# Row-maximum scores in two 64-row halves, earlier transposes of the maxima, and a near band zeroed by VectorE

**Profiler page.** How to read it: one execution, slowest core, us unless ns; L and a number is a source line. 1 busy time by engine, 2 the same in 40 slices (tenths; PEclk the granted TensorE clock), 3 DMA queues, 4 the chain that set the end, 5 groups by cost and what they waited for, 6 DMA issues and landing times.

```text
span 768.9 us, 13307 instructions
## 1 busy us (share of the span) xinstructions
PE 639.2 (83%) x3953; PEld 287.4 (37%) x3957; DVE 496.5 (65%) x976; ACT 378.7 (49%) x708; POOL 479.8 (62%) x425
## 2 busy tenths in 40 slices
PE   4239788889788995999799979997899879888997
PEld 2127332333233432343234323432343334332466
DVE  5417699778989889675567656666666657741111
ACT  3124255555544653465455555565456545547521
POOL 3326073985597465965598459955994599357800
PEclk9655599999978997899899998999899989979999
DMA  5392134016600463017500660066006600501011
GB/s 165 112 295 98 59 85 156 30 44 187 198 28 32 106 212 106 3 37 221 175 20 33 197 198 26 32 195 196 31 32 188 185 37 32 159 25 56 29 55 55
DMA packets 39758, 79.34 MB, mean 103 GB/s; under 512 B 3467, under 2 KB 22827, under 8 KB 39726
## 3 DMA queue, kind: packets, MB, share of 16 engines
q1 hardware_dynamic: 25550, 54.64, 22.5%
q10 hardware_dynamic: 14176, 24.30, 10.3%
HBM read 63.62 MB, written 14.75 MB: 102 GB/s over the span
## 4 chain that ended last, share of the span: by engine, by line
PE 43%; DMA 6%; DVE 4%; issue 4%; ACT 2%; ACTq 1%; DVEq 0%
PE pv_bank L459 11%; PE st_bank L445 8%; PE s_bank L432 8%; DMA Q<-cT 6%; PE st_bank L447 2%; PE s_bank L434 2%; DVE neg_limits L1074 2%; ACT PT L740 2%; PE m L404 2%; PE m L467 1%; PE m L410 1%; PE pv_bank L655 1%; PE m L655 1%; PE st_bank L640 1%; PE s_bank L640 1%
## 5 line engine op out<-in xcount | busy, mean ns | idle before, releaser
L1074 DVE TENSOR_REDUCE neg_limits<-s_bank 128x1 f32<-128x512 f32 x512 | 339.2, 683 | 173.9 <-PE s_bank L434 172.1
L740 ACT ACTIVATE PT<-st_bank 128x512 f32<-128x512 f32 x512 | 292.1, 598 | 229.5 <-PE st_bank L447 224.6
L445 PE MATMUL st_bank<-Q,K 74*128 74x512 bf16 x512 | 203.8, 400 | 46.2 <-DMA Q<-cT 31.9
L432 PE MATMUL s_bank<-K,Q 74*128 74x512 bf16 x512 | 209.6, 412 | 36.9 <-DVE neg_limits L1074 22.9
L459 PE MATMUL pv_bank<-PT,vaug 128*9 128x512 f32 x1024 | 143.4, 634 | 3.5 <-ACT PT L740 0.9
L869 POOL TENSOR_TENSOR qk_prod<-k_near,nat 128x1152 f32<-128x1152 f32 x32 | 84.7, 2648 | 79.8 <-DMA k_near<-k_rows 79.8
L432 PEld LDWEIGHTS s_bank<-K,Q 74*128 74x128 bf16 x512 | 53.7, 105 | 204.1 <-DVE neg_limits L1074 94.1
L434 PE MATMUL s_bank<-band_b,ident_b 128*128 128x132 bf16 (+1 forms) x512 | 119.9, 234 | 0.0
L447 PE MATMUL st_bank<-band_b,ident_b 128*128 128x136 bf16 (+1 forms) x512 | 117.2, 229 | 0.0
L445 PEld LDWEIGHTS st_bank<-Q,K 74*128 74x128 bf16 x512 | 51.6, 101 | 128.9 <-ACT PT L740 46.2
L925 POOL TENSOR_TENSOR v_near<-v_near,rest_data 128x1152 f32<-128x1152 f32 x32 | 77.6, 2455 | 10.4 <-DMA v_near<-v_rows 10.4
(11 more groups left out here) (184 smaller groups left out, 671.8 us busy)
## 6 DMA issues: line engine op xcount, KB each, us to landing
v_near<-v_rows SPq DMA_DIRECT2D x8, 2304.0 KB, 15.1
k_near<-k_rows ACTq DMA_DIRECT2D x16, 1152.0 KB, 12.4
Q<-q_parts_dram SPq DMA_DIRECT2D x32, 288.0 KB
K<-k_parts_dram SPq DMA_DIRECT2D x96, 96.0 KB
q_parts_dram<-q_parts SPq DMA_DIRECT2D x24, 128.0 KB, 7.9
k_parts_dram<-k_parts SPq DMA_DIRECT2D x24, 128.0 KB, 7.0
k_rows<-nat ACTq DMA_DIRECT2D x8, 256.0 KB, 3.7
v_rows<-nat ACTq DMA_DIRECT2D x8, 256.0 KB, 3.9
```

What stands on the lines that cost most here:

```text
L432: pe.matmul(bank, Q[0:ROWS, q, g, n * P:(n + 1) * P], K[0:ROWS, q, g, :], start=True, stop=True)
L445: pe.matmul(bank[:, :], K[0:ROWS, q, g, n * P:(n + 1) * P], Q[0:ROWS, q, g, :], start=True, stop=True)
L740: act.activation(PT[:, n, g, :], st_bank[u % 2][:, :], ACT.Exp).then_inc(S["exp_ready"], 1)
L1074: dve.tensor_reduce(neg_limits[:, q, u // TB, u % TB:u % TB + 1, 0], s_bank[u % 4][:, :], AX.X, ALU.max, negate=True).then_inc(S["max_read ...
```

**Old kernel.**

- median of 3 runs: 775.27 us (767.81 to 776.72)
- profiled execution: 770.7 us, span 768.9 us
- TensorE busy (matmul): 639.2 us, 83%
- VectorE busy: 496.5 us, 65%
- ScalarE busy: 378.7 us, 49%
- GpSimd busy: 479.8 us, 62%
- mean granted TensorE clock: 0.909

**Reference program.**

```python
x  = hidden_states                       # (8, 512, 128), 16 heads of 8
xn = layernorm(x)
q, k, v = heads(xn @ Wq + bq) * 8**-0.5, heads(xn @ Wk + bk), heads(xn @ Wv + bv)
w  = einsum('btd,bsd->bts', q, k)        # 128 score matrices of 512 x 512
w += rel_to_abs(q @ rel_k.T)             # reaches only keys within 4 of the query
p  = softmax(w)
a  = p @ v + abs_to_rel(p) @ rel_v       # again only keys within 4
x  = x + a.merge() @ Wo + bo + expert_ffn(xn)   # top-2 gate, each expert keeps 256 of 512 tokens
```

**Modification.**

`s_units` issues two units together. One uses rows 0 to 63 of `Q` and `K`. The other uses `QH` and `KH`, copies of the upper two heads of a quad that lie in partitions 64 to 127; five more transfers per quad fill them. Only 64 of the 72 product rows enter the row maximum. The mask matmul of `st_unit` is gone: VectorE takes the minimum of the band's exponentials with a tile that holds 0 in the band and 3e38 elsewhere (`mask_near`), and `pv` waits for that. The second part of the maxima moves from GpSimd to VectorE, the transposes of the maxima are issued at units 3, 3, 2, 8 in place of 10, 9, 8, 9, and other small steps are shifted to make room in the bank `m`.

```diff
+        KH = sb("KH", [P, 2, G // 2, T], bf16)     # QH likewise
...
+                upper = size // 2
+                wait(sp, S["s_ps"], upper_free)
+                for first_row, rows, repeats in ((0, PARTS * D, 2), (2 * PARTS * D, HALF - 2 * PARTS * D, 1)):
+                    src = part(q_parts_dram, b, q * size + upper, upper)
...
+                    sp.dma_start(dst, src).then_inc(packed[q], 16)
+                for i in range(PARTS):
...
+                    sp.dma_start(dst, src).then_inc(packed[q], 16)
...
-            for q in range(QUADS - 1):
-                pack(zero, q, 0)
+            for q in range(2):
+                pack(zero, q, 0, 0)
...
-            def s_unit(b, q, u):
+            def s_units(b, q, u):
...
-                wait(pe, S["max_ready"], UNITS * (QUADS * b + q) + u - 3)
-                g, n = u // TB, u % TB
-                bank = s_bank[u % 4][:, :]
-                pe.matmul(bank, Q[0:ROWS, q, g, n * P:(n + 1) * P], K[0:ROWS, q, g, :], start=True, stop=True)
+                wait(pe, S["max_ready"], UNITS * (QUADS * b + q) + u - 2)
+                n, g = u // TB, u // 2 % 2
+                low, high = s_bank[u % 4][:, :], s_bank[u % 4 + 1][:, :]
+                pe.matmul(low, Q[0:HALF, q, g, n * P:(n + 1) * P], K[0:HALF, q, g, :], start=True, stop=True)
+                pe.matmul(high, QH[HALF:P, q % 2, g, n * P:(n + 1) * P], KH[HALF:P, q % 2, g, :], start=True, stop=True)
                 cols, mask = band_columns(n)
-                pe.matmul(bank[:, cols], ident_b[:, :], band_b[:, mask], start=False, stop=True,
-                          skip_group_check=True).then_inc(S["s_ps"], 1)
+                for bank in (low, high):
+                    pe.matmul(bank[:, cols], ident_b[:, :], band_b[:, mask], start=False, stop=True,
+                              skip_group_check=True).then_inc(S["s_ps"], 1)
...
-                pe.matmul(bank[:, :], K[0:ROWS, q, g, n * P:(n + 1) * P], Q[0:ROWS, q, g, :], start=True, stop=True)
-                cols, mask = band_columns(n)
-                pe.matmul(bank[:, cols], ident_b[:, :], band_b[:, mask], start=False, stop=True,
-                          skip_group_check=True).then_inc(S["st_ps"], 1)
+                pe.matmul(bank[:, :], K[0:ROWS, q, g, n * P:(n + 1) * P], Q[0:ROWS, q, g, :], start=True, stop=True)\
+                    .then_inc(S["st_ps"], 1)
...
-                pe.wait_ge(S["exp_ready"], QUADS * UNITS * b + UNITS * q + G * (n + 1))      # pv
+                pe.wait_ge(S["masked_ready"], QUADS * TB * b + TB * q + n + 1)
...
-                if u == (10, 9, 8, 9)[q]:                  # transpose_c
+                if u == (3, 3, 2, 8)[q]:
...
-                        if u % G == 1:                     # pv of the block before
+                        if u % G == 2:
...
+            def mask_near(b, q, n):
+
+                dve.wait_ge(S["exp_ready"], QUADS * UNITS * b + UNITS * q + G * (n + 1))
+                cols, mask = band_columns(n)
+                width = cols.stop - cols.start
+                keep = keep_far[:, mask].rearrange("p (o c) -> p o c", o=1).to_broadcast([P, G, width])
+                dve.tensor_tensor(PT[:, n, :, cols], PT[:, n, :, cols], keep, ALU.min).then_inc(S["masked_ready"], 1)
...
+                dve.wait_ge(S["row_max_ready"], 2 * (QUADS * b + q + 1))      # row_maximum; was GpSimd's second_part
+                dve.tensor_tensor(c_parts[:, 1, :, :], neg_c[:, :, :], c_parts[:, 0, :, :], ALU.subtract)\
+                    .then_inc(S["c_ready"], 1)
+
+            def used_maximum(b, q):
...
+                dve.tensor_tensor(c_used[:, :, q * G:(q + 1) * G], c_parts[:, 0, :, :].rearrange("p g n -> p n g"),
+                                  c_parts[:, 1, :, :].rearrange("p g n -> p n g"), ALU.add).then_inc(S["c_used_ready"], 1)
...
-                second_part(b, 2)                          # GpSimd's body
-                if not last:
-                    for n in range(2):
-                        near_products(b + 1, n)
-                second_part(b, 3)
                 near_minus_max(b)
                 if not last:
-                    for n in range(2, TB):
+                    for n in range(TB):
                         near_products(b + 1, n)
...
-            NEAR_QK_AT = ((2, 0), (2, 3), (2, 8), (2, 11))
+            NEAR_QK_AT = ((2, 3), (2, 6), (2, 9), (2, 13))
...
+                        if u % G == 0:                     # VectorE's body, after the unit's maximum
+                            if u > 0:
+                                mask_near(b, q, u // G - 1)
+                            elif q > 0:
+                                mask_near(b, q - 1, TB - 1)
```

More of the change, by code:

```diff
@@ L51 @@
 ROWS = QK_ROWS + 2
+HALF = 64
 BAND = P + 2 * WINDOW
@@ L107, in build_program @@
         one_col = sb("one_col", [P, 1])
+        keep_far = sb("keep_far", [P, BAND])
         minus_half = sb("minus_half", [P, B * TB])
@@ L135, in build_program @@
         K = sb("K", [P, QUADS, G, T], bf16)
+        QH = sb("QH", [P, 2, G // 2, T], bf16)
+        KH = sb("KH", [P, 2, G // 2, T], bf16)
         vaug = sb("vaug", [P, QUADS, TB, G, D + 1])
@@ L171, in build_program @@
         PT_flat = PT[:, :, :, :].rearrange("p a g t -> p (a g t)")
-        zero_pad = PT_flat[0:WINDOW, 4096:4096 + B * E].rearrange("p (b e) -> p b e", e=E)
-        brow = PT_flat[0:PARTS, 6144:6144 + NPROJ + E]
+        v_near_flat = v_near[:, :, :].rearrange("p a n -> p (a n)")
+        zero_pad = v_near_flat[0:WINDOW, 0:B * E].rearrange("p (b e) -> p b e", e=E)
+        brow = v_near_flat[0:PARTS, B * E:B * E + NPROJ + E]
         xnT_early = PT_flat[:, 0:B * T].rearrange("p (b t) -> p b t", t=T)
@@ L187, in build_program @@
         route_rows = sb("route_rows", [SROW, T])
-        route_high = sb("route_high", [SROW, T], bf16)
-        above = sb("above", [SROW, T], bf16)
+        route_high = pair_eq[:, :, :, :].rearrange("p b e f -> p (b e f)")[0:SROW, :]
+        above = pair_gt[:, :, :, :].rearrange("p b e f -> p (b e f)")[0:SROW, :]
         taken = sb("taken", [SROW, 1])
@@ L204, in build_program @@
                  "v_near_in qk_prod_ready near_qk_ready rel_ps near_ready vaug_ready "
-                 "st_ps exp_ready s_ps max_ready pv_ps pvT_ready o_ps o_raw_ready c_ready cT_ps cT_ready "
+                 "st_ps exp_ready s_ps max_ready masked_ready pv_ps pvT_ready o_ps o_raw_ready c_ready cT_ps cT_ready "
                  "near_c_ready near_p_ready near_v_ready near_den_ready "
@@ L213, in build_program @@
         k_near_in = [sem(f"k_near_in{half}") for half in range(2)]
-        PACK_DMAS = 2 + PARTS
+        PACK_DMAS = 2 + PARTS + 2 + PARTS
         block = ctx.enter_context(nc.Block())
@@ L307, in save_parts, with pack @@
                         sp.dma_start(d, src[:, i, :]).then_inc(S["parts_saved"], 16)
-            def pack(b, q, free):
+            def pack(b, q, free, upper_free):
                 wait(sp, S["st_ps"], free)
@@ L324, in pack @@
                     sp.dma_start(dst, src).then_inc(packed[q], 16)
+                upper = size // 2
+                wait(sp, S["s_ps"], upper_free)
+                for first_row, rows, repeats in ((0, PARTS * D, 2), (2 * PARTS * D, HALF - 2 * PARTS * D, 1)):
+                    src = part(q_parts_dram, b, q * size + upper, upper)
+                    src = bass.AP(tensor=src.tensor, offset=src.offset, ap=[[0, repeats], [row, rows], [1, upper]])
+                    dst = QH[HALF + first_row:HALF + first_row + repeats * rows, q % 2, :, :].rearrange("p g t -> p (g t)")
+                    sp.dma_start(dst, src).then_inc(packed[q], 16)
+                for i in range(PARTS):
+                    repeats = min(PARTS, HALF // D - PARTS * i)
+                    src = part(k_parts_dram, b, i * E * T + q * size + upper, upper)
+                    src = bass.AP(tensor=src.tensor, offset=src.offset, ap=[[0, repeats], [row, D], [1, upper]])
+                    first_row = HALF + i * PARTS * D
+                    dst = KH[first_row:first_row + repeats * D, q % 2, :, :].rearrange("p g t -> p (g t)")
+                    sp.dma_start(dst, src).then_inc(packed[q], 16)
             zero = (0, 0)
@@ L343, in body @@
                 nxt = after(b)
-                pack(b, 3, line(b, units))
+                if first:
+                    pack(b, 2, 0, UNITS)
+                pack(b, 3, line(b, units), line(b, units, 2 * UNITS))
                 if not first:
@@ L351, in body @@
                     for q in range(QUADS - 1):
-                        pack(nxt, q, line(b, units, UNITS * (q + 1)))
+                        pack(nxt, q, line(b, units, UNITS * (q + 1)), line(b, units, UNITS * (q + 3)))
                 if last:
@@ L510, in _ @@
                 for u in range(UNITS):
-                    s_unit(0, q, u)
+                    if u % 2 == 0:
+                        s_units(0, q, u)
                     i = q * UNITS + u
@@ L534, in between @@
```

(125 more changed lines are left out.)

**Predicted.** TensorE was taken to bound steady batches before the change, VectorE after it: 72 us instead of 80 in five batches (-40), early batches +10, so 775 - 40 + 10 = 745 us, range 715 to 780.

**Effect.** The edit cost 25.6% of the run time.

The kernel after the change takes 971.6 us (median of 4 runs, 967.65 to 986.51) where the kernel before takes 772.6 (4 runs). The ratio is 1.256, 95% interval 1.244 to 1.268; the slowest of the four runs (986.51 us, granted clock 0.746 against 0.774 to 0.779 in the others) was in a slow state and is left out of it. The forecast was 745.

A forecast was written before the change was run, and what follows sets the result against it.

The forecast's parts named there:

- 16 minima at 0.75 us: Masking minima of 544 elements added to VectorE in each batch: 0.83 us each at most, 0.75 assumed, so 12 us.
- two small operations: Small operations moved from GpSimd to VectorE, expected to add about 1 us to VectorE's work per batch.
- the early batches: Two or three batches where VectorE also searches routing thresholds, busy 71.5 of 80 us; expected to need 84, together +10.
- a wait for GpSimd: VectorE's sums wait for GpSimd's four key products, now all after the batch's last maximum: about 1 us back per batch.
- the forecast's own rule: VectorE's 64 us in a steady batch cannot be packed tighter than about 90%, as in early batches: 71 us.
- The addition that gave the price: VectorE operation on 288 elements, 0.44 us, scaled in proportion to price each 544-element minimum at 0.83 us at most.
- unfavourable case: Halves do not overlap, TensorE's clock falls, GpSimd wait costs 4 us per batch: 792 us; slower by over 2%: chance 0.12.
- The earlier transposes: Transposes of the maxima issued some six units earlier: about 4 of 5.8 us transfer wait per batch to go.
- the forecast's saving of a whole product: Paired 64-row halves on TensorE hide 32 of 64 row-maximum matmuls, 0.22 us each: 7.0 us a batch.

**Why the prediction was wrong.**

The main cause of the slowdown is the step that zeroes the near band on VectorE (the minimum), by where it stands in the order more than by its length. Moved alone into the kernel before, in place of its mask matmul, it took the time from 776.9 to 940.0 us. Taken out of the change, with the mask matmul back, it took the time from 971.6 to 840.4. With the step kept but put ahead of the unit's row maximum, and the product that waits for it issued one unit later, the kernel took 864.5 us.

**The step that failed: VectorE's work was counted, its place was not.** The forecast took a batch to last as long as VectorE needs for its work. It added 16 minima at 0.75 us and 1 us for two small operations to VectorE's busy time of a batch, got 64 us, divided by the 90% that VectorE had reached in the early batches, and came to 72 us with a wait for GpSimd. That TensorE would wait for the minimum was put at nothing. But TensorE issues in order, and it stops at the product with the values until the minimum is done: 150.9 us over the kernel. The next row-maximum scores are behind that product, and VectorE waits for them: a ring in which both engines stand in turn. In an undisturbed stretch a round of four units took 4.14 us, made of three maxima, the minimum, the product and the next pair of scores, while VectorE's own work in it was about 3.4. The batch took 100.9 us with VectorE busy 73.3 and TensorE 74.6. With the minimum ahead of the maximum and one unit more between minimum and product, 107 us came back although VectorE did the same work, and VectorE's wait for row-maximum scores fell from 194 us to 94.

**The added work was mis-sized as well.** An undisturbed minimum took 0.69 to 0.72 us, as priced, but the mean was 1.12: 18.0 us a batch in place of 12. The two small operations took 4.2 us a batch (33.7 over the kernel) in place of 1. That makes VectorE's 73.3 us in place of 64. By the forecast's own rule, at 90%, this would have given a batch of about 81 us (an estimate from these figures), no gain, but not 100.9.

**The minimum was priced from one operation, one whose second operand lay in PSUM.** The addition that gave the price reads a PSUM bank and took 0.43 to 0.45 us all 16 times; the minimum reads both operands from SBUF, and its durations ran from 0.69 to 3.05 us. Each of the 49 that took over 0.9 us ended 0.55 to 0.59 us after an operation of GpSimd. A step on as many elements with one operand, which leaves the band unmasked, took at most 0.72 us, and lowered the time from 971.6 to 903.4. The Trainium skill says this in "SBUF — State Buffer", section "SBUF: two separate sides": a VectorE operation with two SBUF inputs and a GpSimd operation that reads SBUF take a shared pair of ports exclusively, and the one that comes second waits until the first instruction is over. The trace agrees: an addition of 16 elements per partition took 2.38 us while GpSimd ran an addition of 2.88 us and ended with it, where its median is 0.17.

**The clock had no term in the sum.** The forecast's unfavourable case named it, as falling while TensorE waits for VectorE, and so it did: the mean granted clock fell from 0.909 to 0.779, between its levels of 2.4 and 1.2 GHz. In one stretch it was at 1.00 while TensorE stood for 1.9 us (until 557.87), fell to 0.50 at about 559.3 with TensorE at work again, stayed there through a second wait of 2.6 us, and rose at about 569.5, after TensorE had been at work without a gap from 565.4. Eight matmuls that took 1.05 us at 1.00 took 1.89 at 0.50. The same 3445 matmuls were busy 701.0 us in the kernel after and 620.5 in the run with the one-operand step put ahead of the maximum and the product one unit later. These records overlap, so the 80 us are not a term beside the others: the clock fell with the waits and rose with them, and no run held it fixed.

**The extra transfers were not priced at all.** With the mask back on TensorE the kernel took 840.4 us, and TensorE waited 73 us for the copies of the upper half. Without the extra transfers, the upper half then working on old copies, it took 799.7. Five more transfers in the queue of each quad, with the wait ahead of them, cost some 41 us; in the kernel after, where the ring holds the loop back, TensorE waited only 27 us for the copies. Another 21 us above the kernel before stay open, from one run. Two candidates were not isolated by a run: the new order of GpSimd's products (VectorE waited 49.7 us for them there and 18.1 in the kernel before, 4 us more per batch where the forecast had 1), and the pairing itself, which makes the first unit of a pair wait for one more maximum than before (TensorE waited 33.9 us for the maxima there and 22.9 before).

**What held, and by how much.** The earlier transposes did remove most of the wait for the transfer of the maxima: 31.9 us of TensorE's waits before, 7.7 after, 3 us a batch where 4 were expected. The two 64-row halves do run together, starting 0.01 us apart or less, which agrees with the Trainium skill's "TensorEngine Tiling (Array Packing)", section "Tiling Modes", by which different tiles of the array can execute matmuls in parallel. But the forecast's saving of a whole product, 0.22 us for each of 32 pairs or 7.0 us a batch, is not there:

```profile
553.82 0.38 PE L468 MATMUL st_bank<-Q,K 74*128 74x512 bf16 x1
554.13 0.39 PE L453 MATMUL s_bank<-K,Q 64*128 64x512 bf16 x1
554.14 0.39 PE L454 MATMUL s_bank<-KH,QH 64*128 64x512 bf16 x1
554.46 0.29 PE L457 MATMUL s_bank<-band_b,ident_b 128*128 128x132 bf16 x2
554.58 0.38 PE L468 MATMUL st_bank<-Q,K 74*128 74x512 bf16 x1
```

The mask that follows a pair starts 0.32 us after it (554.14 to 554.46), and so it is in all 154 pairs that ran at full granted clock; one product takes 0.22 (402.80 to 403.02 in the kernel before). That leaves 0.11 of the 0.22 us. And where a pair follows a key-row product, it starts 0.31 us after that (553.82 to 554.13; the median of 77 such places at full granted clock) and not 0.22, which takes back another 0.09. Half of the pairs stand there; the other half follow the product with the values, where no such loss is seen (0.53 us from the start of that product's last matmul to the pair, as to the single product before). By these figures the pairs save an estimated 2 us a batch. None of these gains could show while TensorE was standing.

The unfavourable case of the forecast ended at 792 us. It had the falling clock in it, but it lacked the ring: the order, with the clock that it brings along, is worth 107 us, more than the whole width of the range, 65 us.

**What to carry to other kernels.**

Before moving a step from one engine to another, list who waits for the result and what stands behind that waiter in its queue; if the engine that does the step also waits for something behind there, sum the ring, not the busy times, and put a unit of slack between the two. Price an operation of VectorE by one with its operands in the same memories, and look at the least and the most of its durations, not the mean, when GpSimd is busy. Price a pair of half-height matmuls from the start of what stands ahead of it to the start of what follows, not from the pair alone. Copies that a cheaper layout needs are work of a queue, and count as soon as the loop runs fast enough to wait for them (27 us in the full change, 73 with the minimum taken out).

**What the runs showed of the hardware.**

A VectorE reduction with one SBUF operand was never held up by GpSimd (682 to 722 ns in 128 of 128), a minimum with two took up to 3054 ns on the same elements, and even 16 elements took 2.38 us. All 49 long minima end 0.55 to 0.59 us after an operation of GpSimd. Two 64-row products that start together hold the array for 0.32 us before a following full-height mask, not for the 0.22 of one product, and start 0.31 us after a 74-row product ahead of them, where a matmul of full height starts 0.22 after it. The same 3445 matmuls were busy 620.5, 654.5, 669.3 or 701.0 us, at mean granted clocks of 0.849, 0.816, 0.810 and 0.779, in four runs that differ only in the form of one step on VectorE and in the order of that step and of the product that waits for it.
